# Denominators from the sixth q unit to the first r unit, and the folds of the second sequence two beside each q unit

## What was changed

The order in which the small matmuls take banks 6 and 7 is now built from two tables. In ordinary tiles the denominators stand behind q units 5 and 7, k units 1, 2, 4, 5 and 7, and r unit 0; in ti 8 behind k units 1 to 7 and r unit 0, and there two folds stand behind each q unit and none behind k units. ScalarE's reciprocals (`recip`) and VectorE's products with them (`qn`) move along by two more tables.

```diff
+DEN_AFTER = {("q", 5): 0, ("q", 7): 1, ("kf", 1): 2, ("kf", 2): 3, ("kf", 4): 4, ("kf", 5): 5, ("kf", 7): 6,
+             ("r", 0): 7}
+INV_AFTER = {("q", 6): (0,), ("q", 7): (1,), ("kf", 1): (2,), ("kf", 2): (3,), ("kf", 4): (4,), ("kf", 5): (5,),
+             ("kf", 7): (6, 7)}
+DEN_AFTER_FOLDS = {("kf", 1): 0, ("kf", 2): 1, ("kf", 3): 2, ("kf", 4): 3, ("kf", 5): 4, ("kf", 6): 5,
+                   ("kf", 7): 6, ("r", 0): 7}
+INV_AFTER_FOLDS = {("kf", 2): (0,), ("kf", 3): (1,), ("kf", 4): (2,), ("kf", 5): (3,), ("kf", 6): (4,),
+                   ("kf", 7): (5, 6, 7)}
...
 # banks67
-        for j in range(8):
-            if fold:
-                order.append(("M", ti // NT, j))
-        if ti == 0:
-            order.append(("ks", S - 1))
-        for j in range(8):
-            order.append(("den", ti, j))
-            if fold:
-                order.append(("M", ti // NT, 8 + j))
+        after = DEN_AFTER_FOLDS if fold else DEN_AFTER
+        for u in UNITS:
+            if fold and u[0] == "q":
+                order += [("M", ti // NT, 2 * u[1]), ("M", ti // NT, 2 * u[1] + 1)]
+            if u in after:
+                order.append(("den", ti, after[u]))
+            if ti == 0 and u == ("q", 7):
+                order.append(("ks", S - 1))
...
 # pe_prog, behind each q unit
                 if second:
-                    fold(j, bank67("M", s, j))
+                    fold(2 * j, bank67("M", s, 2 * j))
+                    fold(2 * j + 1, bank67("M", s, 2 * j + 1))
+                if ("q", j) in den_after:
+                    den(ti, den_after[("q", j)])
 # behind each k unit
-                den(ti, j)
-                if second:
-                    fold(8 + j, bank67("M", s, 8 + j))
+                if ("kf", j) in den_after:
+                    den(ti, den_after[("kf", j)])
 # behind r unit 0
+                if kind == "r" and j == 0:
+                    den(ti, den_after[("r", 0)])
...
 # dve_prog, q units
                 if second:
-                    folded(j)
+                    folded(2 * j)
+                    folded(2 * j + 1)
+                for c in inv_after.get(("q", j), ()):
+                    qn(c)
 # k units
                 kact(j)
-                if second:
-                    folded(8 + j)
-                if j >= 2:
-                    qn(j - 2)
...
+                for c in inv_after.get(("kf", j), ()):
+                    qn(c)
 # ahead of the gates
-            qn(6)
-            qn(7)
...
 # act_prog, q units, behind the exponential
+                for c in inv_after.get(("q", j), ()):
+                    recip(ti, c)
 # k units, behind the relu
-                if j > 0:
-                    recip(ti, j - 1)
-            recip(ti, 7)
+                for c in inv_after.get(("kf", j), ()):
+                    recip(ti, c)
```

More of the change, by code:

```diff
@@ L335, in pe_prog @@
             second = ti % NT == 0 and s > 0
+            den_after = DEN_AFTER_FOLDS if second else DEN_AFTER
             e.wait_ge(dXF[q], 16 * (ti // 2 + 1))
@@ L544, in dve_prog @@
             second = ti % NT == 0 and s > 0
+            inv_after = INV_AFTER_FOLDS if second else INV_AFTER
             def folded(m):
@@ L704, in act_prog @@
         for ti in range(NTILE):
+            inv_after = INV_AFTER_FOLDS if ti % NT == 0 and ti > 0 else INV_AFTER
             for j in range(8):
```

## What the kernel has to compute

```python
xn = _layernorm(x)
# attention
qf = elu(q) + 1; kf = elu(k) + 1          # q, k, v = xn @ wq.T, xn @ wk.T, xn @ wv.T
k_sum = sum(kf over time)
denom = sum(qf * k_sum, over a head's 64) + 1e-6
kv = einsum('bhsd,bhse->bhde', kf, v)
attn = (qf @ kv / denom) @ wo.T + bo
# network; x_prev is xn one step earlier
r = sigmoid((mu_r * xn + (1 - mu_r) * x_prev) @ W_r.T)
k_act = relu((mu_k * xn + (1 - mu_k) * x_prev) @ W_k.T) ** 2
y = x + attn + r * (k_act @ W_v.T)
```

## Baseline

| | before |
|---|---|
| median of three runs | 1738.05 us |
| profiled execution: its time | 1739.18 us |
| profiled execution: span of the slowest core | 1737.6 us |
| spans of the eight cores | 1730.8 to 1737.6 us |
| TensorE matmul busy | 1662.3 us (96%) |
| VectorE / ScalarE / GpSimd busy | 961.4 / 769.7 / 394.6 us |
| share of TensorE in the chain that ended last | 91% |
| granted TensorE clock, 1129 to 1146 us (q units of ti 8) | 1.00 |
| granted TensorE clock, 1146 to 1180 us (k units of ti 8) | 0.90 |

### One profiled run, no edit

How to read it: one execution, slowest core, us unless ns; L and a number is a source line. 1 busy time by engine, 2 the same in 40 slices (tenths; PEclk the granted TensorE clock), 3 DMA queues, 4 the chain that set the end, 5 groups by cost and what they waited for, 6 DMA issues and landing times.

```text
span 1737.6 us, 26122 instructions; the slowest of 8 cores (1730.8 to 1737.6 us)
## 1 busy us (share of the span) xinstructions
PE 1662.3 (96%) x8384; PEld 778.3 (45%) x8384; DVE 961.4 (55%) x1658; ACT 769.7 (44%) x1265; POOL 394.6 (23%) x289
## 2 busy tenths in 40 slices
PE   3999999999999999999999999979999999999997
PEld 1455555555554444444444444434444444444443
DVE  3565566656556655565554655555564555645552
ACT  3455454655553442624526245242625436254360
POOL 2666675766662000000000000000000000000000
PEclk9999999999999999999999999999999999999999
DMA  9489884544542122131221312302131221312113
GB/s 195 170 230 211 239 254 134 187 166 158 182 146 73 37 37 56 30 62 37 37 58 33 57 37 37 60 14 50 25 73 37 37 49 25 73 37 37 25 25 49
DMA packets 51221, 151.15 MB, mean 87 GB/s; under 512 B 4240, under 2 KB 20624, under 8 KB 50448
## 3 DMA queue, kind: packets, MB, share of 16 engines
q0 software_dynamic: 24656, 98.58, 25.3%
q1 hardware_dynamic: 26432, 50.90, 9.7%
HBM read 80.26 MB, written 83.89 MB: 94 GB/s over the span
## 4 chain that ended last, share of the span: by engine, by line
PE 91%; ACT 3%; issue 2%; DMA 2%; DVE 2%; SPq 0%; ACTq 0%; POOL 0%; DVEq 0%; POOLq 0%
PE B L375 38%; PE B L201 24%; PE B L343 12%; PE B L355 11%; DMA x_tm<-x 2%; PE B L217 2%; PE B L320 2%; PE B L194 2%; ACT L695 1%; ACT lnd L695 1%; PE B L209 1%; PE B L230 0%; DVE diff L515 0%; DVE qm L569 0%; DVE k_act L562 0%
## 5 line engine op out<-in xcount | busy, mean ns | idle before, releaser
L771 POOL DMA_DIRECT2D y<-yt x64 | 54.3, 849 | 1135.0 <-DVE yt L609 1072.5
L733 ACT ACTIVATE rl<-B 128x512 f32<-128x512 f32 x128 | 76.4, 597 | 446.3 <-PE B L375 446.1
L355 PE MATMUL B<-xk,WT_wkf 128*128 128x512 bf16 x1024 | 246.3, 384 | 2.4 <-DVE xk L528 2.4
L375 PE MATMUL B<-WT_wr,xr 128*128 128x512 bf16 x1024 | 243.5, 381 | 3.8 <-DVE xr L522 3.8
L375 PE MATMUL B<-WT_wvf,k_act 128*128 128x512 bf16 x1024 | 241.9, 379 | 0.3 <-DVE k_act L562 0.2
L375 PE MATMUL B<-M,qm 128*128 128x512 bf16 x1024 | 239.3, 379 | 0.0
L599 DVE SCALAR_TENSOR_TENSOR u<-rl,B 128x512 f32<-128x512 f32 x128 | 88.0, 687 | 253.2 <-PE B L375 223.5
L201 PE MATMUL B<-WT_wv,XF 128*128 128x512 bf16 x992 | 224.2, 379 | 1.3 <-DVE v_tm L435 1.3
L343 PE MATMUL B<-XF,WT_wq 128*128 128x512 bf16 x1024 | 224.8, 379 | 0.0
L201 PE MATMUL B<-WT_wk,XF 128*128 128x512 bf16 x992 | 224.2, 379 | 0.0
L562 DVE SCALAR_TENSOR_TENSOR k_act<-B,rl 128x512 bf16<-128x512 f32 x128 | 88.4, 691 | 140.4 <-ACT rl L722 140.4
(11 more groups left out here) (65 smaller groups left out, 1733.5 us busy)
## 6 DMA issues: line engine op xcount, KB each, us to landing
x_tm<-x SPq DMA_DIRECT2D x64, 512.0 KB, 3.8
y<-x_tm POOLq DMA_DIRECT2D x64, 512.0 KB, 3.5
y<-yt POOLq DMA_DIRECT2D x64, 512.0 KB, 5.3
xnt<-XF POOLq DMA_DIRECT2D x16, 1024.0 KB, 6.7
XF<-xnt SPq DMA_DIRECT2D x16, 1024.0 KB, 5.5
WT_wk<-wk POOLq DMA_DIRECT2D x4, 512.0 KB, 16.1
WT_wv<-wv POOLq DMA_DIRECT2D x4, 512.0 KB, 31.3
WT_wo<-wo POOLq DMA_DIRECT2D x1, 2048.0 KB, 17.1
```

The lines of the kernel that those rows point to most:

```text
L355: m = e.matmul(b[:, :], WT["wkf"][:, c, j * 128:(j + 1) * 128], xk[q][:, c, 0:512], start=(c == 0), stop=(c == NCH - 1))
L375: m = e.matmul(b[:, :], src[:, c, lo:lo + 128], w[:, c, h * 512:(h + 1) * 512], start=(c == 0), stop=(c == NCH - 1))
L733: e.activation(th[j % 2], PS[(NU * ti + AT[("r", j)]) % NR][:, :], AF.Tanh, scale=0.5).then_inc(aTH, 1)
```

## A guess before measuring

TensorE was taken to bound the stage in which the change acts. From 1738.05 us, minus 10 (tile with folds), minus 14.9 (ordinary tiles), plus 0.4 (first tile), came 1713.5 us, range 1708 to 1722.

## Timing with the edit

The edit saved 1.7% of the run time.

With the change the kernel takes 0.9833 of the time before (95% interval 0.9816 to 0.9849): 1709.18 and 1711.03 us against 1737.03 to 1738.26 us. These are executions in which all eight cores were granted 0.99 of the full clock; those with one die at a lower clock are left out on both sides.

A forecast was written before the change was run, and what follows sets the result against it.

The forecast's parts named there:

- TensorE bounds the stage: Changed stage: TensorE idles only at named waits, the largest being denominator matmuls waiting for ScalarE's logarithm, 27.7 us in 21 waits.
- The tile with folds gains 10 us: Ti 8: 17.4 us lost in the k stage; parting folds from denominators gains about 10 us after new costs.
- The new wait that was counted at 6 us: Ti 8, q units: two folds per unit wait for VectorE's copies, a bank back some 3.7 us after unit end; 6 us.
- The forecast's own stretch of a unit: Ti 8, q stage: waiting for VectorE's copies stretches each q unit from 2.16 to about 2.8 us.
- Fourteen ordinary tiles gain 14.9 us: Third denominator's 1.06 us wait behind the 1.28 us table load goes in fourteen tiles, as denominators move to earlier q units.
- The first tile loses 0.4 us: First tile: one product (qn) now stands before its last k mix, costing about 0.4 us.
- The way to slower: Fifteen tiles: late last k activation makes first v unit wait 1.3 us, its matmuls slowed 1.8 us; slower given 0.02.
- the 2 us forecast: Ordinary tiles: ScalarE runs some 2 us behind after the move and catches up by the seventh k unit.
- The price of 1745 us: Kernel time if ScalarE's late last k activation delays the first v unit and the gains go in the same measure.

## Looking back

### Why the prediction came out right

The forecast was 1713.5 us in a range of 1708 to 1722; the kernel takes 1709.18 to 1711.03 us, 0.9833 of before (0.9816 to 0.9849). The main cause is that two kinds of waits of TensorE on PSUM banks 6 and 7, both in the k units, are gone. In fourteen ordinary tiles the third denominator matmul stood until ScalarE's first logarithm, held up by a 1.28 us activation-table load, freed its bank; that gives 20.6 of the 30.8 us. In the first tile of the second sequence, where folds and denominators took the two banks in turn, each denominator waited for the logarithm of the one just before it; that gives 9.8 us, net of a new and smaller wait at its folds. By these measures the sum was some 6 us short (24.5 us forecast, 30.8 us measured), nearly all of it in the ordinary tiles, and the range covered it.

**TensorE bounds the stage.** Right: with its waits for logarithms down from 27.7 to 1.1 us the span fell by 30.0 us, with the same number of instructions on every engine.

**The tile with folds gains 10 us.** Right in sum and in its terms. Parting folds from denominators took the k stage from 34.67 to 16.53 us. The new wait that was counted at 6 us, two folds behind each q unit waiting for VectorE's copies, made the q stage 23.35 us against 17.26 us unhindered (eight units take 13.81 us, sixteen folds 16 x 0.2155), so 6.1 us. The forecast's own stretch of a unit, from 2.16 to 2.8 us, makes 5.1 us for eight; measured, two units took 5.71 us, 2.86 each. The 10 us hold for the slowest cores alone: on three of the eight cores no k unit had been slowed, the k stage had taken 32.2 us, and there this tile gained 7.3 us (89.2 to 81.9). With the folds alone moved, this tile's k stage took 16.84 us and the kernel 1727.63 to 1729.23 us; with the denominators alone moved and the folds left between them, waits of 3.00 and 1.58 us stayed and the k stage took 31.0 us. So it is the turn-taking, not the denominators' early place.

**Fourteen ordinary tiles gain 14.9 us, a wait of 1.06 us each.** The mechanism was right, the size too small: 14 x 1.47 = 20.6 us. One such tile before, with the table load at 1075.73 and the denominator at 1077.96:

```profile
1075.02 1.89 PE L355 MATMUL B<-xk,WT_wkf 128*128 128x512 bf16 x8
1075.12 0.60 ACT L722 ACTIVATE rl<-B 128x512 f32<-128x512 f32 x1 [1.35 <-PE B L355]
...
1077.03 0.69 ACT L695 ACTIVATE lnd<-B,epsden 128x512 f32<-128x512 f32 x1
```

The 1.06 us is the idle time that the trace gives for the third denominator at 1077.96, counted from a modelled matmul end, 1.89 us after the unit's start, while units that follow without a wait start 1.73 us apart. From start to start the third k unit took 1077.96 - 1075.02 = 2.94 us, so the wait cost 1.21 us. The other 0.26 us are small gaps that the list of waits didn't name: on the mean of the fourteen tiles the first v unit came 1.85 us after the r unit, 0.12 us over the pace, and the rest lies in the k stage.

That the load was the cause, and not ScalarE's press of work among the k units, was argued in the forecast and is now shown: with a one-column logarithm behind the sixth q unit, which moves the load and costs 0.29 us of ScalarE, the ordinary tile fell from 72.26 to 70.9 us, within 0.1 us of the 70.79 us of the change, and the kernel took 1715.34 to 1717.66 us. With this and the moved folds, and every denominator where it had been, it took 1707.58 to 1709.76 us. That the ordinary tiles' denominators now go over q, k and r units helps, then, only because it draws the load forward. The Trainium skill, page "ScalarE: Activation LUTs", section "What ACT_TABLE_LOAD costs", gives 1283 ns for such a load, as here, and some 1380 ns for a drain beside it; of a drain the trace shows nothing, as the load starts 0.02 us after the instruction ahead and ScalarE's next one 0.01 us after the load, at every switch amid other work. So a switch costs 1.3 us here, and this measurement decides.

**The first tile loses 0.4 us.** Not borne out, and not settled: over the eight cores this tile took 82.2 to 83.6 us before (mean 82.9) and 81.5 to 83.1 us after (mean 82.6). The spread between cores is over three times the loss that was forecast, and parts of the tile run at a lower clock.

**The way to slower: ScalarE pushed back until the first v unit waits.** ScalarE was pushed back further than the 2 us forecast, by 3.2 us at the first k unit, but it caught up by the eighth, for which it waited 1.09 us: in every ordinary tile the v unit started 1.94 us after the r unit, which is the r unit and a denominator with no wait. In the tile with folds a part of it came: the last k activation ended 0.26 us before the v unit started, and that was 1161.95 - 1159.67 = 2.28 us after the r unit, 0.3 us late. The price of 1745 us doesn't follow from the forecast's own terms: 15 tiles at 1.3 + 1.8 us make 46.5 us, which on 1713.5 us is 1760.

### What to carry to other kernels

When a wait stands once per tile behind an activation-table load, move the load by a tiny activation of the coming set, placed where the engine has slack, before rearranging the real work: here two lines gave the ordinary tiles, to 0.1 us, what the new order of their 112 denominators gave. Where two kinds of work share a ring of two buffers in turn, the ring is only one deep for each; let each kind run in its own stretch. And count waits from start to start against the unhindered pace: the idle time after a modelled end gave 1.06 us where 1.21 us were lost.

### What the runs showed of the hardware

Windows of the kernel before in the k stage of ti 8 (length; busy us of PE, PEld, DVE, ACT, POOL with instructions; granted clock; DMA share; GB/s):

```profile
1153.71:1163.60 9.89, 6.70 (x20) 2.19 (x18) 3.10 (x5) 3.18 (x7) 0.00 (x0) 0.65 0.00 0
1163.60:1179.89 16.29, 9.70 (x43) 4.13 (x44) 6.85 (x12) 7.65 (x13) 0.00 (x0) 1.00 0.00 1
```

On this core, after waits of 0.85 and 3.00 us, the granted clock fell for a time to its lower level (1.2 of 2.4 GHz), a mean of 0.65 in the first window: two k units took 2.96 and 2.94 us instead of 1.89. Yet it was back at 1.00 in the second, where TensorE still waited 1.58 us before almost every denominator.

The waits alone did not decide it. In the same execution cores 2 and 3 waited 0.85 us and then 3.00 and 3.08 us, and stayed at 1.00 through the whole k stage with each unit at 1.89 us, as core 6 did; on core 5 one unit was slowed, on the other four two. The stage took 32.2 us with no unit slowed, 33.5 us with one and 34.7 us with two, so each slowed unit cost some 1.2 us. What made the cores differ stays open. With the change the stage took 16.53 or 16.54 us on all eight cores, at 1.00.
